# VectorE's order inside one chunk of a retention block on eight cores: x's statistics and the scale steps moved ahead of V's second eviction

### What does this kernel compute?

```python
xn = layernorm(x)                                  # x: (2, 8192, 1024)
Q, K, V = xn @ Wq + bq, xn @ Wk + bk, xn @ Wv + bv # 16 heads of 64
scores = einsum('bhsd,bhtd->bhst', Q, K) / sqrt(64)
retained = einsum('bhst,bhtd->bhsd', scores * decay_mask, V)   # 0.99**(s-t), s >= t
normed = (retained - mean) * rsqrt(var + 1e-5) * gamma + beta
s = normed * sigmoid(xn @ Wg + bg) @ Wo + bo
g = silu(gelu(xn @ w1 + b1) @ w2 + b2)             # w1: 1024 x 4096
return x + s * g
```

### Which lines change?

VectorE takes x's statistics (`x_stats`) ahead of V(i, 0)'s eviction and the whole chain of small steps of the scale (`r_scale`, `x_scale`) ahead of V(i, 1)'s eviction and the state's update; the chain for chunk 2 stands right behind K(0). ScalarE normalises chunk 2 before it writes the first block-diagonal state. SyncE issues the load of w1's rest one turn earlier in its queue's program. The last unit of 512 columns is split 256, 128, 128 in place of 256, 256.

```diff
--- before.py
+++ after.py
@@ -30,8 +30,9 @@
 D128 = float(D ** 128)
 NGF = 4
 
-UN = [(q, 0, 512) for q in range(2 * NC - 1)] + [(2 * NC - 1, 0, 256), (2 * NC - 1, 256, 256)]
-UG = [0, 8, 16, 24, 33]
+UN = [(q, 0, 512) for q in range(2 * NC - 1)] + [(2 * NC - 1, b0, w) for b0, w in
+                                                 ((0, 256), (256, 128), (384, 128))]
+UG = [0, 8, 16, 24, 34]
 
 
 C_SQ, C_SUM, C_KD, C_EPS, C_BQ, C_BK, C_B1, C_MH, C_TRI, C_ID = 0, 26, 27, 28, 29, 37, 45, 77, 78, 206
@@ -266,10 +267,11 @@
             if i + 3 < NC:
                 e.wait_ge(a_xn, i + 2)
                 x_chunk(i + 3)
-            if i == NC:
+            if i == NC - 1:
                 e.wait_ge(p_q, 2 * NC)
                 e.wait_ge(l_w1c, 16 * 6)
                 e.dma_start(out=W3[:, :], in_=w1b[:, :]).then_inc(l_w1r, 16)
+            if i == NC:
                 e.wait_ge(p_g, 2 * NC)
                 e.wait_ge(l_w2c, 16 * 8)
                 e.dma_start(out=WGO[:, 0:8192], in_=w2b[:, 0:8192]).then_inc(l_w2g, 16)
@@ -304,7 +306,7 @@
             if q + 2 < 2 * NC:
                 again(q + 2)
         e.wait_ge(l_out[0], 16 * NC)
-        e.wait_ge(l_out[1], 16 * (NC + 1))
+        e.wait_ge(l_out[1], 16 * (NC + 2))
 
 
     def pool_prog(e):
@@ -566,6 +568,9 @@
                                    ).then_inc(d_as, 1)
 
         K(0)
+        x_stats(2)
+        rsqrt(slice(8, 9))
+        x_scale(2)
         v.wait_ge(p_s0, 1)
         after_step()
         for hh in range(2):
@@ -574,9 +579,6 @@
                             ALU.add).then_inc(d_su, 1)
         V(0, 0)
         V(0, 1)
-        x_stats(2)
-        rsqrt(slice(8, 9))
-        x_scale(2)
         for i in range(1, NC + 1):
             a = i - 1
             if i < NC:
@@ -585,19 +587,20 @@
                 mask(a, b)
             G(a, 0)
             G(a, 1)
+            if i + 2 < NC:
+                x_stats(i + 2)
             if i < NC:
                 V(i, 0)
             r_stats(a, 0)
             r_stats(a, 1)
-            if i < NC:
-                V(i, 1)
-                state(a)
             if i + 2 < NC:
-                x_stats(i + 2)
                 r_scale(8)
                 x_scale(i + 2)
             else:
                 r_scale(9)
+            if i < NC:
+                V(i, 1)
+                state(a)
             late(a)
 
 
@@ -760,8 +763,8 @@
         xT(1)
         Q(0, 0)
         Q(0, 1)
+        xnorm(2)
         sbd(0)
-        xnorm(2)
         for i in range(1, NC):
             o = i - 2
             turned(i)
```

### What did one profiled run look like?

How to read it: one execution, slowest core, us unless ns; L and a number is a source line. 1 busy time by engine, 2 the same in 40 slices (tenths; PEclk the granted TensorE clock), 3 DMA queues, 4 the chain that set the end, 5 groups by cost and what they waited for, 6 DMA issues and landing times.

```text
span 895.7 us, 16367 instructions; the slowest of 8 cores (888.0 to 895.7 us)
## 1 busy us (share of the span) xinstructions
PE 859.1 (96%) x6015; PEld 455.9 (51%) x6112; DVE 407.9 (46%) x747; ACT 306.4 (34%) x520; POOL 155.5 (17%) x155
## 2 busy tenths in 40 slices
PE   7899988999999999999989999999999999999997
PEld 3464645555556555666534444444444444444444
DVE  5753467787888887776700133101340014400144
ACT  4641225445444544443533200432013321133110
POOL 3541022333333333334310000000000000000000
PEclk9999999999999999999999999999999999999999
DMA  8989998555555555444589133100431013310132
GB/s 257 324 150 181 195 210 137 101 101 101 103 104 112 108 105 108 73 73 72 165 282 308 45 119 127 36 1 11 127 111 36 1 30 112 106 36 1 36 106 95
DMA packets 24990, 100.83 MB, mean 113 GB/s; under 512 B 2768, under 2 KB 3024, under 8 KB 20688
## 3 DMA queue, kind: packets, MB, share of 16 engines
q1 hardware_dynamic: 21600, 69.89, 24.8%
q0 software_dynamic: 3312, 29.89, 22.3%
HBM read 110.78 MB, written 31.46 MB: 159 GB/s over the span
## 4 chain that ended last, share of the span: by engine, by line
PE 71%; DVE 14%; DMA 6%; issue 5%; POOL 1%; SPq 1%; DVEq 1%; ACT 1%; POOLq 0%; ACTq 0%
PE ring L811 39%; PE psc L811 16%; PE pR L811 14%; DVE EB L565 4%; DMA xnT<-cxp 3%; DMA WW<-w1b 3%; DVE EB L553 2%; DVE EB L559 2%; DVE bnst L387 1%; DVE bnst L388 1%; DVE nT L404 1%; PE ring L1039 1%; DVE nT L402 1%; DVE nY L407 1%; POOL scA L318 1%
## 5 line engine op out<-in xcount | busy, mean ns | idle before, releaser
L811 PE MATMUL ring<-xnT,WW 128*128 128x128 bf16 (+1 forms) x1776 | 227.0, 288 | 3.8 <-DMA WW<-w1b 2.9
L811 PEld LDWEIGHTS ring<-xnT,WW 128*128 128x128 bf16 x1792 | 133.9, 98 | 98.6 <-issue 5.5
L811 PE MATMUL ring<-WW,xnT 128*128 128x512 bf16 x735 | 168.1, 382 | 5.3 <-issue 3.3
L611 DVE TENSOR_TENSOR EB<-psc,EB 128x512 f32<-128x512 f32 (+1 forms) x17 | 11.5, 676 | 285.1 <-PE psc L811 285.1
L714 ACT ACTIVATE CHB<-ring,CHB 128x512 bf16<-128x512 f32 x128 | 88.0, 688 | 132.0 <-PE ring L811 132.0
L811 PEld LDWEIGHTS ring<-WW,xnT 128*128 128x128 bf16 x768 | 73.7, 98 | 86.7 <-issue 3.4
L805 ACT ACTIVATE EB<-EB 128x512 f32<-128x512 f32 (+1 forms) x33 | 20.4, 619 | 203.6 <-DVE EB L611 203.6
L645 ACT ACTIVATE AB<-ring,CHB 128x128 bf16<-128x128 f32 x128 | 36.7, 369 | 89.1 <-PE ring L811 89.1
L355 POOL TENSOR_TENSOR AB<-AB,CHB 128x1024 f32<-128x1024 f32 x16 | 37.6, 2350 | 138.6 <-ACT AB L672 138.6
L811 PE MATMUL psc<-AB,CHB 128*128 128x512 bf16 (+1 forms) x268 | 59.6, 373 | 0.2
L811 PE MATMUL psc<-WW,CHB 128*128 128x512 bf16 (+1 forms) x266 | 59.3, 373 | 0.3
(11 more groups left out here) (156 smaller groups left out, 951.8 us busy)
## 6 DMA issues: line engine op xcount, KB each, us to landing
CHB<-xseg SPq DMA_DIRECT2D x16, 512.0 KB, 7.8
w2b<-w POOLq DMA_DIRECT2D x8, 1024.0 KB, 12.1
EB<-xseg SPq DMA_DIRECT2D x32, 256.0 KB, 3.6
EB<-s_scr SPq DMA_DIRECT2D x32, 256.0 KB, 3.7
out<-EB SPq DMA_DIRECT2D x31, 256.0 KB, 2.2
w1b<-w POOLq DMA_DIRECT2D x6, 1024.0 KB, 12.5
WW<-w1b SPq DMA_DIRECT2D x1, 6144.0 KB, 25.5
xnT<-cxp SPq DMA_DIRECT2D x4, 1024.0 KB, 32.7
```

Source lines behind the costliest of these rows:

```text
L611: v.tensor_tensor(z, bank[4 + u % 4][:, 0:w], b2S[:, c0:c0 + w], ALU.add).then_inc(d_z, 1)
L811: return t.matmul(o, l, r, start=start, stop=stop, skip_group_check=True)
```

### What were the times without the change?

| what | us |
|---|---|
| median of 3 runs | 897.46 |
| the profiled execution's own time | 897.22 |
| its span, slowest core (the others 888.0 to 895.1) | 895.7 |
| TensorE matmul busy | 859.1 (96%) |
| VectorE, ScalarE, GpSimd busy | 407.9, 306.4, 155.5 |
| TensorE's one wait for ScalarE's `xnorm` (L631), before chunk 1's transposes | 2.5 |
| TensorE's waits for ScalarE's normalised prefix tiles (L722), 8 gaps | 8.3 |
| last matmul to the end of the span | 4.6 |

### What was predicted before the run?

TensorE, busy 96% of the span, was taken to bound the kernel, so only its waits could be won. The terms +13.8, +0.3 and -12.1 gave +2.0 on 897.2, about 899, shaded to 898 us, range 884 to 902.

### What happened to the run time?

The changed kernel takes 898.58 us (median of 10 runs) beside 896.31 us for the kernel before (median of 10). The profiled execution took 898.92 us, its slowest core 897.4 us; the cores span 894.0 to 897.4 us, where before they spanned 888.0 to 895.7 us.

The account below looks back on a forecast made before the run.

Parts of the forecast that it names:

- The new wait: In the chunks, O waits for V(i, 1)'s eviction behind the scale's small steps: 1.15 us in each of 12 chunks, +13.8.
- O's old start: In a middle chunk before the change, O was taken to start at 239.65; the new wait was priced from there.
- The last two chunks: Chunks without x's statistics, where the new wait was to add perhaps 0.3 us.
- The old wait for As: In the chunks, TensorE waits 13 times for VectorE's As ahead of the transposes; removing this was to win 6.7 us.
- The waits outside the chunks: TensorE's waits for the normalised chunk 2, 2.5 us, and for w1's rest, 2.9 us; the change should remove both.
- The last unit in three: New split of the last unit, priced at 0 since its last two VectorE chains follow each other without a gap.
- The other side that it named: In the chunks, small steps slip past GpSimd, no new wait arises and all 12.1 us are won: 885 us.

### Why was the prediction right in the net and off in its terms?

**The main cause.** The kernel became slower because V(i, 1)'s eviction was put behind the small steps of the scale, and the first of these that reads two SBUF inputs is held while GpSimd's tensor multiplication runs: 1.81 us in the median in place of 0.16 us. TensorE's output projection waits for that eviction, 1.3 us in a middle chunk and 17.7 us in all. With the eviction and the state update alone put back ahead of the steps the kernel took 878.1 us in place of 898.6; with GpSimd's multiplications cut to 16 columns, and VectorE's order left as changed, it took 878.8 us. The same cut on the kernel before gave nothing (895.95 beside 896.19 us). It takes both, the order and GpSimd's long operation. This costs 20.5 us; the waits that the change removes, with what came behind them, and the new split of the last unit are worth 19.6 us, so that the kernel comes out only 2.3 us slower in the medians.

**The new wait: mechanism and moment right, size too small.** The prediction took V(i, 1)'s eviction to be held to GpSimd's end plus a chain of 2.5 us, and priced the wait at 1.15 us in 12 chunks and 0.3 us in the last two together, 14.1 us. Seen from GpSimd's end, eviction and O came within 0.1 us of where it put them. But it took O's old start from a row that holds 15 of O's 16 matmuls: with the record of the first one missing the row begins one matmul late, at 239.65, while the transposes of KT began at 238.99 and an unhindered O begins 0.45 us behind those (230.70 and 231.15 with the eviction in front), so near 239.44. In that measure a chunk loses 240.89 - 239.44 = 1.45 us (240.89 is O's start after the change, 239.82, moved by the 1.07 us by which the same point of the chunk lies earlier in that trace), and the periods say the same: 21.77 us a middle chunk beside 20.32 us with the eviction in front. The last two chunks, priced at 0.3 us, cost 1.3 and 0.5 us, and the first, not priced, 0.5 us around the one wait for As that is left. From chunk 1's KT to chunk 15's the order costs 301.85 - 281.89 = 20.0 us, with the 0.5 us behind them 20.5 us, as much as the two kernels' medians differ (898.58 and 878.09 us).

**The old wait for As: gone, as forecast, but worth more.** The prediction took 6.7 us from the row of the wait. A middle chunk of the kernel before needs 21.03 us beside 20.32 us with the eviction in front, 0.71 us more, of which the row of the wait has 0.46 us. On the slowest core the profile books a gap of 0.23 us behind each wait as "issue"; other cores of the same run have the same period and no such gap in any row. With the eviction in front the stretch from chunk 1's KT to chunk 15's needs 281.89 us, in the kernel before 292.10 us: 10.2 us. What the prediction did not see is that this wait too seems to have come from GpSimd: the write of As took 3.1 us in the old order and 1.28 us in the new one, where it ends before GpSimd's addition of bo starts. That this collision explains the old wait is read from durations and not shown by a run: none took the addition away.

**The waits outside the chunks: gone, as forecast, but worth more.** They were priced at their lengths, 2.5 and 2.9 us. Behind the first the granted clock fell to 1.2 GHz for a stretch on seven cores, where it cost 4.4 us, and not on the eighth, where it cost 2.7 us; behind the second it fell on three cores, the slowest among them, which lost 4.6 us (468.1 us from chunk 15's KT to the end, beside 463.5 us on the two cores that did not wait). With all but the order in the chunks kept, the kernel took 888.1 us, 8.0 us faster than before.

**The last unit in three: priced at 0, near it.** From chunk 15's KT to the end the kernels with the new split need 463.0 to 463.2 us where no wait lies in between, those with the old one 463.5 to 463.6 us on the cores without a wait: some 0.4 us won.

**The sum.** The prediction had +14.1 and -12.1, so +2.0; measured were about +20.5 and -19.6 (10.2, 4.4, 4.6 and 0.4), so +0.9. The slowest cores' spans differ by 1.7 us, of which 0.9 us lie ahead of x's second transposes, where cores of one kernel differ by more than that; the medians differ by 2.3 us. The forecast of 898 was near the 898.6 measured because errors of 6.4 and 7.5 us with opposite signs cancelled: the mechanism was foreseen, the closeness of the number was luck. The other side that it named, steps that slip past GpSimd and a time of 885 us, was the right counterfactual with too small a gain: where they do slip past, the kernel takes 878.

### What carries over to other kernels?

Before you move small VectorE operations, lay GpSimd's operations of the same chunk beside them: a one-column step with two SBUF inputs, 0.16 us by itself, took 1.8 us here, more than twice an eviction of 0.69 us, and whatever stands behind it in VectorE's program pays. Keep evictions that TensorE waits for in front; here they read one operand from PSUM and ran beside GpSimd at their usual 0.69 us. And price a wait of TensorE by comparing the period of the loop, or the stretch, with a run or core that lacks the wait, since what is lost behind a wait, to restarting and to a lower clock, is not in its row.

### What did the runs show of the hardware that I had not expected?

- A gap of TensorE of 2.5 us brought a stretch at 1.2 GHz on seven cores and none on the eighth; in the run of the kernel before with GpSimd's multiplications cut, the clock stayed at 1.00 on four cores of eight, which needed 26.4 us from x's second transposes to chunk 1's KT, and fell on the other four, which needed 27.9 to 28.1 us. The length of the gap does not decide it: in the wait for w1's rest, with matmuls back to back ahead of it, 2.15 us brought the lower clock on core 1 and 2.83 us did not on core 0. The same program pays 1.7 us or nothing behind such a gap.
- The small steps with one SBUF input were not held in these traces. In the last chunk of the changed kernel two of them ran in 0.15 us inside a GpSimd multiplication, and the next, with two inputs, was held to its end:

```profile
429.91 2.35 POOL L359 TENSOR_TENSOR AB<-AB,CHB 128x1024 f32<-128x1024 f32 x1
...
430.04 0.15 DVE L397 TENSOR_SCALAR nY<-vE 128x1 int32<-128x1 int32 x1
...
430.30 0.15 DVE L400 TENSOR_SCALAR nY<-nY 128x1 int32<-128x1 int32 x1
430.56 1.72 DVE L404 TENSOR_TENSOR nT<-nY 128x1 f32<-128x1 f32 x1
```

That held step (`nT = nY * nY`) reads the same column twice, so here two reads of one address counted as two inputs.
